# The 64-best attention: a compare with the 64th best weight itself, and seven columns written by GpSimd

**Profile.** The page is one execution under the profiler, slowest core; times in us unless marked ns, Lnnn a source line. Parts: engine busy times, 40 slices in busy tenths (PEclk is TensorE's granted clock), DMA queues, the critical chain, the costliest instruction groups (busy, mean ns, idle before and its releaser), DMA issues. The chain is left out here.

```text
span 6407.2 us, 88542 instructions
## 1 busy us (share of the span) xinstructions
PE 4999.6 (78%) x28920; PEld 2687.3 (42%) x28975; DVE 4003.5 (62%) x13674; ACT 3175.6 (50%) x4742; POOL 2594.7 (40%) x1354
## 2 busy tenths in 40 slices
PE   5888899999578667677677666669966758888887
PEld 3444533333234344444444444446643433333325
DVE  4565444444445599999999999822354456666651
ACT  2422022222134499899899888812212313555561
POOL 1001155545420488888889887720022021000000
PEclk8999999999779687777677677679977868999998
DMA  4400100000052211101001100030004413222200
GB/s 86 72 1 0 35 11 11 1 1 1 4 86 36 65 31 28 36 25 33 27 25 28 32 14 14 9 90 1 1 14 81 67 35 76 42 52 42 42 11 27
DMA packets 175866, 206.78 MB, mean 32 GB/s; under 512 B 49380, under 2 KB 156652, under 8 KB 172012
## 3 DMA queue, kind: packets, MB, share of 16 engines
q1 hardware_dynamic: 136548, 139.15, 9.5%
q10 hardware_dynamic: 38856, 61.95, 5.7%
HBM read 144.68 MB, written 55.49 MB: 31 GB/s over the span
## 5 line engine op out<-in xcount | busy, mean ns | idle before, releaser
L1283 DVE MAX8 l_candidates<-psum 128x8 f32<-128x95 f32 (+1 forms) x4352 | 897.4, 253 | 131.6 <-PE psum L1097 130.8
L1110 PE MATMUL psum<-ident,l_probs 128*128 128x128 f32 (+1 forms) x3328 | 660.5, 356 | 363.9 <-ACT l_probsT L1200 338.1
L1013 POOL TENSOR_TENSOR l_below<-l_exps,l_signs 128x1601 f32<-128x1601 f32 x256 | 801.2, 3130 | 302.9 <-ACT l_signs L1216 296.8
L1020 POOL TENSOR_TENSOR l_probs<-l_exps,l_kept_signs 128x1601 f32<-128x1601 f32 x256 | 801.9, 3133 | 1.9 <-ACT l_kept_signs L1223 1.9
L1110 PEld LDWEIGHTS psum<-ident,l_probs 128*128 128x128 f32 (+1 forms) x3328 | 509.3, 184 | 552.5 <-ACT l_probsT L1200 440.7
L4035 ACT ACTIVATE l_ring<-psum 128x512 f32<-128x512 f32 (+1 forms) x832 | 460.6, 597 | 364.5 <-PE psum L3975 363.2
L4109 DVE TENSOR_REDUCE l_maxima<-psum 128x2 f32<-128x800 f32 (+1 forms) x512 | 482.3, 987 | 139.7 <-PE psum L3938 136.1
L1973 POOL TENSOR_TENSOR l_sums<-l_sums,l_ring 128x1024 f32<-128x1024 f32 x192 | 451.0, 2349 | 286.3 <-ACT l_ring L2091 284.9
L1097 PE MATMUL psum<-l_ks,l_qs 96*128 96x512 bf16 (+1 forms) x1024 | 321.1, 455 | 265.1 <-ACT l_exps L1243 264.4
L2091 ACT ACTIVATE l_ring<-psum 128x1024 f32<-128x1024 f32 (+1 forms) x208 | 213.1, 1024 | 614.9 <-PE psum L2053 614.9
L1243 ACT ACTIVATE l_exps<-psum,l_negmax 128x1601 f32<-128x1601 f32 x256 | 408.7, 1596 | 146.0 <-DVE l_negmax L1275 144.6
(11 more groups left out here) (627 smaller groups left out, 9286.2 us busy)
## 6 DMA issues: line engine op xcount, KB each, us to landing
l_ks<-l_k_parts SPq DMA_DIRECT2D x384, 50.0 KB, 2.0
l_ks<-l_k_parts SPq DMA_DIRECT2D x96, 200.1 KB, 7.0
l_ks<-l_k_parts ACTq DMA_DIRECT2D x54, 256.0 KB, 8.6
l_ctx_rows<-ctx_dram SPq DMA_DIRECT2D x8, 1536.0 KB
l_k_parts<-l_parts SPq DMA_DIRECT2D x90, 128.0 KB
l_qs<-l_q_parts ACTq DMA_DIRECT2D x36, 256.0 KB, 14.3
l_v_kept<-l_v SPq DMA_DIRECT2D x4, 1872.0 KB, 6.3
l_k_parts<-l_parts SPq DMA_DIRECT2D x24, 300.0 KB, 3.1
```

The source lines that it names most:

```text
L1013: pool.tensor_tensor(best.below[:, 0:M], best.exps[:, n % EXPS], bufs.signs[:], ALU.mult).then_inc(below_ready, 1)
L1020: pool.tensor_tensor(best.probs[:, n % 2], best.exps[:, n % EXPS], bufs.kept_signs[:], ALU.mult).then_inc(probs_ready, 1)
L1110: last = t_.transpose(core.psum[0:r, 4 * BANK + j * P:4 * BANK + (j + 1) * P], best.probs[:, n % 2, (kt + j) * P:(kt + j) * P + r], core.i ...
L1283: vec.max(bufs.candidates[:, n % 2, i * BEST:(i + 1) * BEST], core.psum[:, c:c + w]).then_inc(segment_step, 1)
```

**Old kernel.**

| What | Before |
|---|---|
| Median of three runs | 6405.16 us |
| The profiled execution, its span | 6408.89 us, 6407.2 us |
| ScalarE Exp (L1243) x256, mean | 1596 ns, idle before it 146.0 us in all |
| ScalarE Sign on the edge (L1216) x256, mean | 1636 ns |
| ScalarE Sign on the bound (L1223) x256, mean | 1621 ns, idle before it 1.4 us in all |
| ScalarE copy of turned weights (L1200) x512, mean | 850 ns |
| GpSimd product for the weights below (L1013) x256, mean | 3130 ns, idle before it 302.9 us in all |
| GpSimd product for the kept weights (L1020) x256, mean | 3133 ns, idle before it 1.9 us in all |
| VectorE wide max of 1608 columns (L1292) x256, mean | 1827 ns, idle before it 9.8 us in all |
| VectorE segment maxima (L1283) x4352, mean | 253 ns, idle before them 131.6 us in all |
| VectorE bound (L1298) x256 | 153 ns each |
| VectorE, ScalarE, GpSimd busy in 2800 to 3000 us | 191.48, 189.55, 182.35 of 200 us |
| the same in 3800 to 4000 us | 188.87, 175.46, 160.78 of 200 us |
| TensorE clock granted there | 0.79 and 0.69 of full speed |

**Reference program.**

```python
def _topk_softmax(scores, k):            # k = 64
    flat = scores.reshape(-1, S)         # S = 1601
    vals, idx = jax.lax.top_k(flat, k)
    p = jax.nn.softmax(vals, axis=-1)
    rows = jnp.arange(flat.shape[0])[:, None]
    attn = jnp.zeros_like(flat).at[rows, idx].set(p)
    return attn.reshape(B, H, L, S)
...
scores = jnp.einsum('bhld,bhsd->bhls', qh, kh) * SCALE
attn = _topk_softmax(scores, dyn_k)
out = jnp.einsum('bhls,bhsd->bhld', attn, vh)
```

**Patch.** The seven columns are written by GpSimd with a tensor_scalar (step times balance, compared with -1, so 0 or 1 where Sign gave -1 to 1), ahead of its first product. VectorE no longer computes the bound. ScalarE compares each weight, times -(1 + 2^-23), with the 64th best weight itself as the bias, so the sign of kept weights is now negative; the copy out of PSUM turns it back with scale -1, and the final test on the counts has its sign turned as well. The buffer of the 8 largest has two places, so that ScalarE can still read one while VectorE writes the other.

```diff
@@ -1008,8 +1008,12 @@
 
             def below(n):
                 pool.wait_ge(counted, n + 1)
-                if n >= 1:
+                if n == 0:
+                    pool.wait_ge(steps_ready, BEST - 1)
+                else:
                     pool.wait_ge(below_taken, n)
+
+                pool.tensor_scalar(best.below[:, M:M + BEST - 1], bufs.steps[:], bufs.balance[:, n % 2:n % 2 + 1], -1.0, ALU.mult, ALU.is_gt).then_inc(beyond_ready, 1)
                 pool.tensor_tensor(best.below[:, 0:M], best.exps[:, n % EXPS], bufs.signs[:], ALU.mult).then_inc(below_ready, 1)
 
             def keep(n):
@@ -1198,7 +1202,7 @@
 
                     act.wait_ge(values_ready, (n - SLOTS) // TT + 1)
                 nc.scalar.activation(best.probsT[:, n % SLOTS, kt:kt + count],
-                                     core.psum[:, 4 * BANK:4 * BANK + count * P].rearrange("p (k n) -> p k n", n=P), ACT.Relu).then_inc(turned_copied, 1)
+                                     core.psum[:, 4 * BANK:4 * BANK + count * P].rearrange("p (k n) -> p k n", n=P), ACT.Relu, scale=-1.0).then_inc(turned_copied, 1)
 
             def count_below(n):
                 act.wait_ge(edge_ready, n + 1)
@@ -1217,20 +1221,12 @@
                                      accum_out=bufs.balance[:, n % 2:n % 2 + 1]).then_inc(counted, 1)
 
             def check(n):
-                act.wait_ge(bound_ready, n + 1)
+                act.wait_ge(below_taken, n + 1)
                 if n >= 1:
                     act.wait_ge(probs_ready, n)
-                nc.scalar.activation(bufs.kept_signs[:], best.exps[:, n % EXPS], ACT.Sign, bias=bufs.bound[:, n % 2:n % 2 + 1],
-                                     accum_out=best.wrong[:, n:n + 1]).then_inc(checked, 1)
-
-            def look_beyond(n):
-
-                act.wait_ge(counted, n + 1)
-                if n == 0:
-                    act.wait_ge(steps_ready, BEST - 1)
-                else:
-                    act.wait_ge(below_taken, n)
-                nc.scalar.activation(best.below[:, M:M + BEST - 1], bufs.steps[:], ACT.Sign, scale=bufs.balance[:, n % 2:n % 2 + 1], bias=1.0).then_inc(beyond_ready, 1)
+
+                nc.scalar.activation(bufs.kept_signs[:], best.exps[:, n % EXPS], ACT.Sign, scale=-1.0 - 2.0 ** -23,
+                                     bias=bufs.next_best[:, n % 2, BEST - 1:BEST], accum_out=best.wrong[:, n:n + 1]).then_inc(checked, 1)
 
             for name in beginning:
                 copy_made(name)
@@ -1254,8 +1250,6 @@
                     count_below(n - EDGE)
                 if 0 <= n - BOUND < N:
                     check(n - BOUND)
-                if 0 <= n - EDGE < N:
-                    look_beyond(n - EDGE)
                 if 0 <= n - TURN < N:
                     copy_turned(n - TURN, 0)
                 if n in during:
@@ -1289,13 +1283,10 @@
             def take_below(n):
                 dve.wait_ge(below_ready, n + 1)
                 dve.wait_ge(beyond_ready, n + 1)
-                vec.max(bufs.next_best[:], best.below[:]).then_inc(below_taken, 1)
-
-            def bound_it(n):
-                dve.wait_ge(below_taken, n + 1)
                 if n >= 2:
+
                     dve.wait_ge(checked, n - 1)
-                vec.tensor_scalar(bufs.bound[:, n % 2:n % 2 + 1], bufs.next_best[:, BEST - 1:BEST], 2.0 ** -24 - 1.0, None, ALU.mult).then_inc(bound_ready, 1)
+                vec.max(bufs.next_best[:, n % 2], best.below[:]).then_inc(below_taken, 1)
 
             def rounds(n):
                 for k in range(1, 2 * ROUNDS + 1):
@@ -1312,8 +1303,6 @@
                         vec.match_replace(here, taken, here, TAKEN).then_inc(round_step, 1)
                     if k == 1 and n >= BOUND:
                         take_below(n - BOUND)
-                    if k == 2 and n >= BOUND:
-                        bound_it(n - BOUND)
                     if n + 1 < N:
                         for i in beside.get(k, []):
                             segment(n + 1, i)
@@ -1341,11 +1330,10 @@
                     rounds(n)
                 elif n - BOUND < N:
                     take_below(n - BOUND)
-                    bound_it(n - BOUND)
             dve.wait_ge(out_kept, B * HB)
             dve.wait_ge(checked, N)
             wrong, wrong_heads = best.wrong[:, 0:N], best.wrong[:, N:N + B * HB]
-            step(vec.tensor_scalar(wrong, wrong, float(2 * TOP - M + 1), None, ALU.is_gt))
+            step(vec.tensor_scalar(wrong, wrong, float(M - 2 * TOP - 1), None, ALU.is_lt))
             step(vec.reduce_max(wrong_heads, wrong.rearrange("p (h q) -> p h q", q=TT), AX.X))
             step(vec.reduce_max(best.wrong[:, N + B * HB:N + B * HB + 1], wrong_heads, AX.X))
```

More of the change, by code:

```diff
@@ L895, in best_keys_stage @@
                "exp_ready", "below_ready", "beyond_ready", "below_taken", "counted", "probs_ready", "checked", "probs_turned", "turned_copied",
-               "values_ready", "output_copied", "output_turned", "out_kept", "segment_step", "round_step", "bound_ready", "steps_ready", "dve_step") as (
+               "values_ready", "output_copied", "output_turned", "out_kept", "segment_step", "round_step", "steps_ready", "dve_step") as (
             block, *held):
@@ L901, in best_keys_stage @@
          exp_ready, below_ready, beyond_ready, below_taken, counted, probs_ready, checked, probs_turned, turned_copied,
-         values_ready, output_copied, output_turned, out_kept, segment_step, round_step, bound_ready, steps_ready, dve_step) = held
+         values_ready, output_copied, output_turned, out_kept, segment_step, round_step, steps_ready, dve_step) = held
         stored, v_stored, keys_loaded = (stored_0, stored_1), (v_stored_0, v_stored_1), (keys_loaded_0, keys_loaded_1)
@@ L1463 @@
     steps: object
-    bound: object
 def segments_of(keys):
@@ L2924, in l1_xattn @@
                     signs=mb("signs", [P, M], BF16), kept_signs=mb("kept_signs", [P, M], BF16),
-                    candidates=mb("candidates", [P, 2, BEST * len(segments_of(M))]), edge=mb("edge", [P, 2, BEST]), next_best=mb("next_best", [P, BEST]),
-                    edge_exp=mb("edge_exp", [P, 2]), balance=mb("balance", [P, 2]), steps=mb("steps", [P, BEST - 1]), bound=mb("bound", [P, 2]))
+                    candidates=mb("candidates", [P, 2, BEST * len(segments_of(M))]), edge=mb("edge", [P, 2, BEST]), next_best=mb("next_best", [P, 2, BEST]),
+                    edge_exp=mb("edge_exp", [P, 2]), balance=mb("balance", [P, 2]), steps=mb("steps", [P, BEST - 1]))
                 best_keys_stage(core, ctx_in, best, up, down, bq, bk, bv, v, bufs)
```

**After the run.** Run time went up by 3.3%.

The changed kernel takes 6624.89 us (median of 4 runs, 6604.42 to 6636.78), the kernel before 6408.09 us beside it. The ratio is 1.033, with a 95% interval of 1.0304 to 1.0356.

A forecast was written before the change was run, and what follows sets the result against it. The pace was set by a loop from maximum to exponentials (ScalarE), next scores (TensorE), segment maxima (VectorE) and back. ScalarE's 9 to 14 us gain, less 0 to 3 us for GpSimd, gave 6,393 us, range 6,375 to 6,408.

The forecast's parts named there:

- The rival to the slow side: Stage of the 64 best keys: GpSimd's added operation costs 0.5 us or more, delaying its product; about 6,430 us; slower given 0.09.
- GpSimd's operation: Seven columns ahead of GpSimd's product, estimated 0.2 us a tile, mostly absorbed in its idle time; loss 0 to 3 us.
- The 9 to 14 us from ScalarE: ScalarE loses the seven-column sign: 0.19 us a tile gained at the 49 to 72 tiles where it may reach exponentials late.
- The bound on VectorE: VectorE drops the bound, 153 ns, in the stage of the 64 best keys; inside a wait for a max, counted as nothing.
- The earlier start of the compare: ScalarE's compare starts after the 64th weight, not the bound; gives nothing, as it stands behind the other compare.

**Why the prediction was wrong.**

**The main cause: a path that had never run.** The forecast was 6,393 us and the time was 6624.89. The kernel has a branch behind the stage of the 64 best keys that recomputes every tile (128 queries by 1601 keys) in which a row kept more than 64 weights. Before the change no tile took it, and the next stage began 2.95 us after the flags that say which tiles to recompute. After it two tiles of 256 took it, and the next stage began 213.2 us after the flags. With the compare alone changed the kernel took 6609.4 us, 1.0316 times the one before, and again recomputed two tiles. With the full change and the rows of 65 weights let through it recomputed none and took 6413.86 us, 211.0 us less.

**The step that failed.** The forecast priced each instruction that the diff moved and took the work as otherwise the same. Its sum therefore has no term for the branch, which is worth 211.0 us. It never asked whether the new compare decides every element as the old one did, though the diff shows both formulas and the test on the count.

**How one float decides it.** This is worked out from the formulas in float32. Let t be the 64th best weight, u the step to the next float32 below it, and m between 1 and 2 the leading part of the number. The old bound was t(1 - 2^-24), that is t less m/2 times u, which rounds to t - u. If a 65th weight stood exactly at t - u, its difference from the bound was 0. With a Sign of 0 it was multiplied by 0, the count was off by one, and the test allowed one. The new compare takes t - x(1 + 2^-23). For x = t - u this is t - (t - u + m u), up to a part in millions, which is (1 - m)u: negative, and a negative sign now means kept. The row has 65, and the test calls it.

The runs bear on what comes of these formulas. Letting 65 through removed both tiles. A margin four times as wide caught nine. The old kernel with its bound one or two floats lower, and nothing else changed, caught two, at the same places of the loops within 0.6 us. The Trainium skill, "ScalarE: Activation LUTs", in "Step-by-step: what each stage is for", says that scale and bias are applied as one fused multiply-add with a single rounding; by that rule (1 - m)u isn't rounded away to 0, unless m is within a float or so of 1. The runs agree in the count of tiles, but none shows the single rounding by itself, nor the Sign of 0 in the old kernel. The weights of the failing rows weren't read out.

**The rival to the slow side was the wrong one.** The forecast gave as its strongest way to a slower kernel that GpSimd's small operation costs 0.5 us or more, pushes its product past VectorE's wide max, and gives about 6,430 us. With the columns alone on GpSimd the kernel took 6418.69 us, a ratio of 1.0004. The true danger stood nowhere in the sum, so the range (up to 6,408 us) was too narrow by over 200 us.

**GpSimd's operation was mis-sized.** It was put at 0.2 us from a cast of 65 columns (245 ns), with most of it absorbed and 0 to 3 us of loss. From 2400 to 3900 us it took 335 ns:

```profile
L1016 POOL TENSOR_SCALAR l_below<-l_steps,l_balance 128x7 f32<-128x7 f32 x192 | 64.3, 335 | 170.4 <-ACT l_signs L1220 148.5 <-PE psum L1114 21.3
```

Most of its 86 us (256 times 335 ns) was absorbed, but more than 3 us came through: VectorE's wide max waited 25.4 us for GpSimd's product over the whole stage where it had waited 9.4.

The Trainium skill, "GPSIMD Engine Reference", in "3.1 Elementwise — side-by-side cycle accounting", puts the dispatch of an instruction on VectorE at about 156 ns and says that GpSimd has two software dispatch hops where VectorE has one. The trace agrees in direction: VectorE's one-column bound took 153 ns in the kernel before and GpSimd's seven columns took 335 ns. No run separates the dispatch from the work.

**The 9 to 14 us from ScalarE did not come.** The forecast took each tile in which Exp did not wait for the maximum as one where ScalarE came late, and gave it 0.19 us. Between 2,400 and 4,150 us it counted 49 such tiles, from 217 tiles at 8.05 us. The trace has 226 there, so it should have counted 58, and 11 to 14 us in all. The kernel before, 2400 to 4150 us, first ScalarE's Exp (busy us, mean ns, idle before), then waits (total us, times, longest us):

```profile
L1243 ACT ACTIVATE l_exps<-psum,l_negmax 128x1601 f32<-128x1601 f32 x226 | 360.8, 1596 | 127.6 <-DVE l_negmax L1275 126.2
```

```profile
PE psum L1110 <- POOL l_probs L1020: 14.6, 35, 2.5
ACT l_v L1190 <- PE psum L268: 10.8, 18, 1.2
...
DVE l_next_best L1292 <- POOL l_below L1013: 2.6, 14, 0.3
```

The waits of the changed kernel in the same window:

```profile
POOL l_below L1016 <- ACT l_signs L1220: 176.2, 170, 2.7
...
ACT l_exps L1239 <- DVE l_negmax L1269: 143.9, 170, 1.4
...
PE psum L1114 <- POOL l_probs L1024: 62.0, 133, 1.1
...
DVE l_candidates L1277 <- PE psum L1101: 35.0, 90, 2.8
...
ACT l_v L1194 <- PE psum L268: 26.3, 19, 3.1
...
DVE l_next_best L1289 <- POOL l_below L1017: 16.0, 56, 0.6
```

Exp did not wait at 58 of 226 tiles before and at 55 of 225 after, so nearly all of those tiles stayed. Much of ScalarE's freed time became idle time ahead of Exp (126.2 to 143.9 us) and ahead of its copies of new values (10.8 to 26.3 us). VectorE waits less for scores (55.5 to 35.0 us) but more for GpSimd's product (2.6 to 16.0 us), and TensorE waits 62.0 us for the kept weights where it waited 14.6.

From first to last Exp the kernels with the columns on ScalarE took 1980.4, 1981.2 and 1982.9 us, and those with the columns on GpSimd 1988.4 (twice), 1988.8 and 1995.4. So in the traces moving them lengthened the stage by 5.5 to 15 us where a gain was forecast; the timed runs cannot tell that from nothing (ratio 1.0007, 0.9996 to 1.0019, for the full change with the rows of 65 let through). That the delay of GpSimd's chain is the reason is read from the waits; no run delays that chain alone.

**The bound on VectorE was judged rightly in the kernel as it was.** Leaving it out was counted as nothing, since it lay inside a wait for another max. With the columns on ScalarE the stage took 1980.4 us with it and 1982.9 without. With the columns on GpSimd it took 1995.4 us with it, in one profile, and 1988.4 to 1988.8 without, in three. Why it differs there stays open.

**The earlier start of the compare was judged rightly too.** That the compare of the kept weights no longer waits for the bound was counted as nothing. It stands behind the other compare in ScalarE's order, and idle time ahead of it was 1.4 us before and 1.3 us after.

**What to carry to other kernels.**

When a diff changes a comparison, a rounding or a threshold, look first for branches, flags and fallbacks that hang on its outcome, and work both formulas through for the two nearest values that can occur; a branch that has no rows in the profile before can still be nearly the whole result. Price such a path by what it would run (here 58 us a tile and some 100 us outside the tiles), and give it a chance of its own in the range. Where work moves off an engine, look also at who waits directly behind the moved piece on the engine that receives it; here the wide max waited 16 us more for GpSimd's product.

**What the runs showed of the hardware that was not expected.**

- A GpSimd tensor_scalar on 128x7 float32 took 335 ns, and the 7-column Sign that it replaced took 0.29 us on ScalarE, of which only 0.19 us kept the next instruction from starting. Moving so small an operation to GpSimd made it no cheaper.
- The loops and branches around the recomputing are not small: with two tiles recomputed out of 4 batches by 16 heads, 97 us of the 213 us held none of the recomputing. With nine tiles, 656.6 us less nine times 58 leaves about 135 us. That it is the stepping is read from the code, as the traces show no work in that time.
- A difference of a few floats in a compare can be counted in the trace: 0 and 2 recomputed tiles with factors of 1 - 2^-24 and 1 - 3 x 2^-24 on the bound, 2 and 9 with 1 + 2^-23 and 1 + 2^-21 on the weights.
